# Two mixture tiles' gating chains and nine expert units placed between the last attention scores

## The edit

- Nine expert units (before: four) and the whole chain of the second mixture tile stand between the last scores.
- Writing the inverse ("send") is an item of its own. The first is put after the last sums of an earlier query tile; the load of the second tile's denominators comes right behind the loads of the first tile, one query tile earlier than before.
- The first chain uses banks 4 and 5 with its turns in 6 and 7; the second uses 6 and 7; the first sixteen units alternate over banks 4 and 5. The sums of landmark rows begin in bank 7 without the former product with zeros.
- Early buffers change places in SBUF (pb behind kb1), and the first exponential also waits for the stores of v of seven tiles.

```diff
+EARLY = 9
+TURN, EP, LP = 2, 4, 7
...
     for p in range(NT + 1):
-        more = p + 1 < NT
-        if more:
-            order.append(("mix", "in", p + 1))
+        more = 0 < p < NT - 1
+        if more or p == 0:
+            ahead = max(p + 1, 2)
+            order += [("mix", "send", ahead), ("mix", "in", ahead)] if p != 1 else []
...
-            if p + 2 < NT and n == FINISH_HOT:
+            if 0 < p and p + 2 < NT and n == FINISH_HOT:
                 order.append(("mix", "den", p + 2))
...
-    put = {last[first - 1]: [("mix", "weights")], last[first + 1]: [("mix", "den", 0)], last[first + 3]: [("mix", "in", 0)],
-           last[first + 4]: [("mix", "den", 1)]}
+    put = {last[first - 1]: [("mix", "weights")], last[first + 1]: [("mix", "den", 0)], last[first + 2]: [("mix", "send", 0)],
+           last[first + 3]: [("mix", "in", 0), ("mix", "den", 1)]}
     scores = [i for i, st in enumerate(order) if st[0] == "s" and i > ends]
-    early = [("mix", "in", 1)] + [("mix", "e", 0, n) for n in range(E // 2)]
-    for item, at in zip(start_items(0) + early, (2, 8, 28, 36, 40, 44, 56, 64, 74, 80, 96, 112, 128)):
+    early = [("mix", "e", 0, n) for n in range(EARLY)]
+    for item, at in ([(("mix", "send", 1), 4), (("mix", "in", 1), 12), (("mix", "den", 2), 20)] + list(zip(start_items(0), (6, 9, 20, 25, 28, 31, 37, 42))) +
+                     list(zip(start_items(1), (52, 56, 68, 73, 76, 79, 85, 90))) +
+                     [(x, 47 + 11 * n) for n, x in enumerate(early)]):
         put.setdefault(scores[at], []).append(item)
...
+    def start_bank(self, p):
+
+        return (4, 6)[p] if p < 2 else 0
+
     def turn_bank(self, p):
-        return 6 if p == 0 else 2
+        return 6 if p < 2 else TURN
+
+    def unit_bank(self, u):
+
+        return EP + (u % 2 if u < UNITS else u % EBANKS)
...
+        elif kind == "send":
+            sp.wait_ge(sem["inv"], p + 1)
+            sp.dma_start(scr.r[MIX_ORDER[p]], self.inv[:]).then_inc(sem["r_out"], 16)
         elif kind == "in":
             i = MIX_ORDER[p]
-            sp.wait_ge(sem["inv"], p + 1)
-            sp.dma_start(scr.r[i], self.inv[:]).then_inc(sem["r_out"], 16)
             sp.wait_ge(sem["r_out"], 16 * (p + 1))
...
                         if u == 0:
                             act.wait_ge(sem["p3"], 4 * NT)
+                            act.wait_ge(sem["v_out"], 16 * (NT - 1))
...
-            k.pb, k.kb1 = eb("pb", [P, PSLOTS, G, T]), eb("kb1", [P, G, N], BF16)
+            k.kb1, k.pb = eb("kb1", [P, G, N], BF16), eb("pb", [P, PSLOTS, G, T])
```

More of the change, by code:

```diff
@@ L459 @@
 EBANKS = 3
-EP, LP = 4, 7
+EARLY = 9
+TURN, EP, LP = 2, 4, 7
 MIX_NAMES = ["d_in", "inv", "r_out", "den_in", "o_in", "xc_in", "m_dve", "m_pool", "on", "o_ps", "m_var", "m_rstd", "off", "m_xn",
@@ L533, in __init__, with unit_before @@
         self.gt, self.hot, self.inv = low("gt", [E, T]), low("hot", [P, SUB, M]), low("inv_den", [H, T])
+    def start_bank(self, p):
+        return (4, 6)[p] if p < 2 else 0
     def half(self, p, s):
-        return self.ps[:, (4 if p == 0 else 0) + s // 2, (s % 2) * D:(s % 2 + 1) * D]
-    def logit_bank(self, p):
-        return 4 if p == 0 else 0
+        return self.ps[:, self.start_bank(p) + s // 2, (s % 2) * D:(s % 2 + 1) * D]
     def turn_bank(self, p):
-        return 6 if p == 0 else 2
+        return 6 if p < 2 else TURN
+    def unit_bank(self, u):
+        return EP + (u % 2 if u < UNITS else u % EBANKS)
+    def unit_before(self, u):
+        return max([w for w in range(max(0, u - EBANKS), u) if self.unit_bank(w) == self.unit_bank(u)], default=None)
     def sync(self, sp, item, stored):
@@ L585, in tensor @@
                 pe.wait_ge(sem["biased"], SUB * p)
-            if p == 1:
+            if p == 2:
                 pe.wait_ge(sem["out_sb"], len(ORDER))
@@ L598, in tensor @@
             pe.wait_ge(sem["tn"], p + 1)
-            if p == 0:
-                pe.wait_ge(self.wsem["zero"], 1)
-                pe.matmul(ps[0:M, LP, 0:D], self.hot[:, 0, :], self.hot[:].rearrange("p s m -> p (s m)"), start=True, stop=True)
             for s in range(SUB):
                 for c in range(DC):
-                    mm = pe.matmul(ps[:, self.logit_bank(p), s * E:(s + 1) * E], self.xt[p % 2][:, c, s * P:(s + 1) * P], k.gate_w[:, c, :],
+                    mm = pe.matmul(ps[:, self.start_bank(p), s * E:(s + 1) * E], self.xt[p % 2][:, c, s * P:(s + 1) * P], k.gate_w[:, c, :],
                                    start=(c == 0), stop=(c == DC - 1))
@@ L609, in tensor @@
             for s in range(SUB):
-                mm = pe.transpose(ps[0:E, self.logit_bank(p) + 1, s * P:(s + 1) * P], self.gate[:, p % 2, s, :], k.ident[:, :])
+                mm = pe.transpose(ps[0:E, self.start_bank(p) + 1, s * P:(s + 1) * P], self.gate[:, p % 2, s, :], k.ident[:, :])
             mm.then_inc(sem["gt_ps"], 1)
@@ L620, in tensor @@
             s, e = n // (E // 2), 2 * (n % (E // 2))
[L621 to L624, removed]
+            if n == 0:
+                pe.wait_ge(sem["biased"], SUB * (p + 1))
+            if self.unit_before(u) is not None:
+                pe.wait_ge(sem["e_used"], self.unit_before(u) + 1)
             for c in range(DC):
-                mm = pe.matmul(ps[:, EP + u % EBANKS, :], self.xt[p % 2][:, c, s * P:(s + 1) * P],
+                mm = pe.matmul(ps[:, self.unit_bank(u), :], self.xt[p % 2][:, c, s * P:(s + 1) * P],
                                self.we[:, c, e:e + 2, :].rearrange("p e n -> p (e n)"), start=(c == 0), stop=(c == DC - 1))
@@ L633, in tensor @@
                 pe.wait_ge(sem["tn"], min(p + 2, NT))
-            transpose_tile(pe, ps, self.turn_bank(1), self.fn, k.ident, sem["f_xn"], SUB * p, sem["f_ps"])
+            transpose_tile(pe, ps, TURN, self.fn, k.ident, sem["f_xn"], SUB * p, sem["f_ps"])
             pe.wait_ge(sem["hot"], p + 1)
+            if p == 0:
+                pe.wait_ge(sem["biased"], SUB * 2)
             for s in range(SUB):
-                mm = pe.matmul(ps[0:M, LP, 0:D], self.hot[:, s, :], self.fn[:, s, :], start=False, stop=True, skip_group_check=True)
+                mm = pe.matmul(ps[0:M, LP, 0:D], self.hot[:, s, :], self.fn[:, s, :], start=(p == 0 and s == 0), stop=True, skip_group_check=True)
             mm.then_inc(sem["l_ps"], 1)
@@ L644, in vector @@
         if kind == "den":
-            if p == 0:
-                dve.memset(self.hot[:], 0.0).then_inc(self.wsem["zero"], 1)
             dve.wait_ge(sem["d_in"], 16 * (p + 1))
@@ L658, in vector @@
             dve.wait_ge(sem["gl_ps"], p + 1)
-            ch.link(dve.tensor_tensor(lg[:], ps[:, self.logit_bank(p), 0:SUB * E].rearrange("p (s e) -> p s e", s=SUB),
+            ch.link(dve.tensor_tensor(lg[:], ps[:, self.start_bank(p), 0:SUB * E].rearrange("p (s e) -> p s e", s=SUB),
                                       bc(k.gate_b[:, :], 1, [P, SUB, E]), ALU.add))
@@ L689, in vector @@
             dve.wait_ge(sem["e_ps"], u + 1)
-            bank = ps[:, EP + u % EBANKS, :]
+            bank = ps[:, self.unit_bank(u), :]
             ch.link(dve.scalar_tensor_tensor(out=x1, in0=bank[:, 0:D], scalar=g[:, e:e + 1], in1=x1, op0=ALU.mult, op1=ALU.add))
@@ L735, in scalar @@
             act.wait_ge(sem["gt_ps"], p + 1)
-            act.activation(self.gt[:], ps[0:E, self.logit_bank(p) + 1, :], ACT.Copy).then_inc(sem["gt"], 1)
+            act.activation(self.gt[:], ps[0:E, self.start_bank(p) + 1, :], ACT.Copy).then_inc(sem["gt"], 1)
         elif kind == "fnorm":
@@ L744, in scalar @@
             act.wait_ge(sem["f_ps"], p + 1)
-            act.activation(k.xn3t[:, :, i * T:(i + 1) * T], ps[:, self.turn_bank(1):self.turn_bank(1) + DC, :], ACT.Copy).then_inc(sem["f_out"], 1)
+            act.activation(k.xn3t[:, :, i * T:(i + 1) * T], ps[:, TURN:TURN + DC, :], ACT.Copy).then_inc(sem["f_out"], 1)
 def attend(nc, io, k, ps, scr):
@@ L773, in attend @@
         wsem = stage_sems(ctx, nc, "projw", ["in_", "ones"])
-        msem = stage_sems(ctx, nc, "mixw", ["in_", "zero", "lt_ps", "lt"])
+        msem = stage_sems(ctx, nc, "mixw", ["in_", "lt_ps", "lt"])
         x, xn, xt, rest, w, qkp, v, pb = k.x, k.xn, k.xt, k.rest, k.w, k.qkp, k.v, k.pb
@@ L1774, in build @@
             eb = lambda n, shape, dt=F32: early.enter_context(nc.sbuf_tensor(n, shape, dt))
-            k.pb, k.kb1 = eb("pb", [P, PSLOTS, G, T]), eb("kb1", [P, G, N], BF16)
+            k.kb1, k.pb = eb("kb1", [P, G, N], BF16), eb("pb", [P, PSLOTS, G, T])
         with ExitStack() as early:
             eb = lambda n, shape, dt=F32: early.enter_context(nc.sbuf_tensor(n, shape, dt))
-            k.x, k.xn, k.xt = eb("x_a", [P, 2, SUB, D]), eb("xn_a", [P, SUB, D]), eb("xt_a", [P, 2, DC, T])
-            k.rest, k.w = eb("rest", [P, 4, T]), eb("w_qkv", [P, 3, DC, D])
-            k.qkp, k.v = eb("part", [P, 2, 2, 3, DC, T], BF16), eb("v_a", [P, 2, SUB, H, 2 * DH])
+            k.qkp, k.x = eb("part", [P, 2, 2, 3, DC, T], BF16), eb("x_a", [P, 2, SUB, D])
```

(2 more changed lines are left out.)

## The computation

```python
x = x + attention(layernorm(x))      # causal, 16 heads of 16, softmax(QK/4) V, then Wout
x = x + mixture(layernorm(x))        # 8 experts 256x256, top 2 by logits, softmax over the two
x = x + landmark_attention(layernorm(x))   # 64 landmarks, exp(-dist/T), solve
x = x + x @ sign(W).T
# mixture:
logits = x @ gate_w.T + gate_b
logits = where(in top 2, logits, -inf)
out = einsum('bseo,bse->bso', x @ expert_w + expert_b, softmax(logits))
```

## Where the time went without the edit

| What | Value |
|---|---|
| time, median of 3 | 2421.08 us (2416.88 to 2427.57) |
| profiled execution | 2416.76 us, its span 2415.0 us |
| TensorE (PE) busy | 2303.0 us, 95% |
| VectorE (DVE) busy | 1912.3 us, 79% |
| ScalarE (ACT) busy | 1431.1 us, 59% |
| 1600 to 1650 us: PE, DVE, ACT busy | 35.38, 6.45, 24.57 us; granted clock 0.80 |
| 1650 to 1700 us: PE, DVE, ACT busy | 45.70, 7.66, 34.71 us; granted clock 0.97 |
| 1700 to 1750 us: PE, DVE, ACT busy | 45.22, 22.80, 13.22 us; granted clock 0.97 |

### Profiler output for the unedited kernel

How to read it: one execution, slowest core, us unless ns; L and a number is a source line. 1 busy time by engine, 2 the same in 40 slices (tenths; PEclk the granted TensorE clock), 3 DMA queues, 4 the chain that set the end, 5 groups by cost and what they waited for, 6 DMA issues and landing times. The chain is left out here.

```text
span 2415.0 us, 37337 instructions
## 1 busy us (share of the span) xinstructions
PE 2303.0 (95%) x13148; PEld 984.2 (41%) x13148; DVE 1912.3 (79%) x4642; ACT 1431.1 (59%) x2820; POOL 275.8 (11%) x398
## 2 busy tenths in 40 slices
PE   5999999999999999999999999979999998999898
PEld 3533333333333333333333333323455554666354
DVE  4998999888898889999999898841376765788675
ACT  2426777777777777777777776757311111775553
POOL 4321000000000001000000000011111101000453
PEclk9979999999999999999999999989999998999999
DMA  5761200001100103100001000011111100000001
GB/s 158 251 191 45 66 24 23 12 1 34 34 18 19 43 12 101 43 23 12 12 12 51 1 6 6 6 32 37 37 34 48 34 21 1 1 1 2 1 27 44
DMA packets 93802, 91.99 MB, mean 38 GB/s; under 512 B 10528, under 2 KB 81072, under 8 KB 93616
## 3 DMA queue, kind: packets, MB, share of 16 engines
q1 hardware_dynamic: 93616, 89.62, 12.3%
HBM read 55.37 MB, written 33.82 MB: 37 GB/s over the span
## 5 line engine op out<-in xcount | busy, mean ns | idle before, releaser
L1050 ACT ACTIVATE pb<-ps 128x512 f32<-128x512 f32 (+3 forms) x2304 | 1086.3, 586 | 454.8 <-PE ps L988 452.9
L1098 DVE TENSOR_REDUCE mx<-ps 128x1 f32<-128x512 f32 x1792 | 1099.1, 682 | 104.8 <-PE ps L965 101.9
L988 PE MATMUL ps<-qb,kb 98*128 98x512 bf16 (+3 forms) x2304 | 805.0, 366 | 12.8 <-ACT pb L1050 7.3
L965 PE MATMUL ps<-kb,qb 96*128 96x512 bf16 (+3 forms) x2304 | 798.9, 369 | 17.5 <-DVE mx L1098 7.2
L1003 PE MATMUL ps<-pb,vb 128*32 128x512 f32 (+2 forms) x4608 | 516.9, 566 | 0.8 <-POOL pb L1139 0.8
L988 PEld LDWEIGHTS ps<-qb,kb 98*128 98x128 bf16 x2304 | 218.4, 97 | 414.0 <-ACT pb L1050 248.7
L965 PEld LDWEIGHTS ps<-kb,qb 96*128 96x128 bf16 x2304 | 219.1, 98 | 371.9 <-DVE mx L1098 156.3
L1103 DVE CUSTOM_DVE_ANT_0 masked<-ps,own_mask 128x384 bf16<-128x384 f32 (+3 forms) x512 | 225.2, 485 | 49.2 <-PE ps L965 48.3
L1139 POOL TENSOR_SCALAR_AFFINE_SELECT pb<-pb 128x512 f32<-128x512 f32 x128 | 81.2, 635 | 1424.2 <-ACT pb L1050 1424.2
L1003 PEld LDWEIGHTS ps<-pb,vb 128*32 128x32 f32 x4608 | 121.0, 110 | 233.7 <-issue 138.5
L626 PE MATMUL ps<-w_e,xt_c 128*128 128x512 f32 x256 | 117.4, 602 | 0.0
(11 more groups left out here) (261 smaller groups left out, 1785.7 us busy)
## 6 DMA issues: line engine op xcount, KB each, us to landing
qb<-q_parts SPq DMA_DIRECT2D x192, 64.0 KB, 2.6
kb<-k_parts SPq DMA_DIRECT2D x192, 64.0 KB, 2.9
v_ones<-v_a SPq DMA_DIRECT2D x8, 1024.0 KB, 5.8
vb<-v_ones SPq DMA_DIRECT2D x32, 256.0 KB, 3.5
attn_sums<-ob SPq DMA_DIRECT2D x32, 256.0 KB, 2.2
q_parts<-part SPq DMA_DIRECT2D x24, 256.0 KB, 3.6
k_parts<-part SPq DMA_DIRECT2D x24, 256.0 KB, 2.9
x_a<-in_L_attn_x SPq DMA_DIRECT2D x8, 512.0 KB, 4.6
```

The costliest lines, as they stand in the source:

```text
L965: pe.matmul(ps[:, bank, 0:wide], qb[0:KROWS, n % QSLOTS, j, s * P:(s + 1) * P], kb[g % 2][0:KROWS, j, b * T:b * T + wide], start=True, sto ...
L988: pe.matmul(ps[:, u % SSLOTS, o:T], kb[g % 2][0:SROWS, j, c * P:(c + 1) * P], qb[0:SROWS, n % QSLOTS, j, o:T], start=True, stop=True).then ...
L1050: act.activation(pb[:, q % PSLOTS, j, o:T], ps[:, u % SSLOTS, o:T], ACT.Exp).then_inc(sem["probs"], 1)
L1098: dve.tensor_reduce(to, ps[:, bank, 0:wide], AX, ALU.max).then_inc(sem["max_used"], 1)
```

## Expected

The prediction took TensorE to bound the changed stretch. It summed 4.9 us of longer stall less 2.4 and 3.4 us of gains to about -1 us, forecasting 2420 us, between 2409 and 2430.

## Timing with the edit

Change in run time: +0.35%.

The changed kernel takes 2428.9 us (median of 20 runs, 2422.86 to 2438.91) against 2420.34 us for the kernel before (20 runs): ratio 1.0035, 95% interval 1.0027 to 1.0043. It is about 8.6 us slower, where the prediction's sum had it about 1 us faster.

What follows compares the result with a forecast made beforehand.

Steps and rivals of the forecast that it cites:

- the prediction's sum: TensorE's waits in the changed stretch: 4.9 - 2.4 - 3.4, about -1 us, so slightly faster.
- the stall: TensorE's largest idle time before: 11.8 us before the first output projection, forecast to move to the last maxima's turning.
- the sum had 4.9: TensorE at the turning of the last maxima: about 17 us of stall in place of 11.8, about 4.9 us worse.
- The forecast of about 17 us: TensorE's stall at the last maxima's turning, with denominators landing near 1606 us and maxima combined near 1612.7.
- The rival by which the denominators land within 3 us: Queue: denominators land fast despite the loads, stall nearly goes, about 2408 us; chance of faster by over 0.5%: 0.2.
- nearly halve the stall: First projection: early send saving about 2 us and projection four scores later, taken alone, nearly halve 11.8 us.
- 2.4 us of the second tile's wait: TensorE in the later scores: the 2.4 us wait for the second tile's normalised rows counted as a gain.
- 3.4 us of the 7.3 us at the exponentials: TensorE in the later scores: 3.4 us less waiting for ScalarE, as some thirteen more items each give catch-up time.
- the stages behind keep their work: Stages behind the changed stretch: their work stays as it was; no gain or loss was put on them.
- the prediction put the clock at next to nothing: Clock after the longer stall: the lower clock takes little more or gives little back; no size given.

## Afterwards

### Why the prediction was wrong: the stall was found, the gains against it were not there

The main cause of the measured loss of 8.6 us (ratio 1.0035) is the new place of the second mixture tile's denominators: a 32 KB load right behind five loads of 1.5 MB together, with its reciprocal ahead of the attention's last four maxima in VectorE's order. Put after those maxima, with all else of the change kept, the kernel measured 0.9997 (0.9987 to 1.0006); put alone into the kernel before, 1.0033 (1.0021 to 1.0046). Put just ahead of the loads, with the reciprocal still ahead of the maxima, it measured 0.9985 (0.9974 to 0.9996). The part is enough for the loss, and without it there is none. It takes both places: with the load after the maxima the data still took 6.2 us to be there, behind the same loads, and nothing was lost.

**The stall moved, as forecast.** The prediction said that TensorE would no longer stop at the first projection but at the turning of the last maxima. It did: 14.1 us in place of 11.8, a loss of 2.3 us where the sum had 4.9. The forecast of about 17 us was too long, since it let the denominators land near 1606 us and they were there at 1603.84. In the kernel before with this part alone, where the inverse is still sent just ahead of the loads, the wait was 17.5 us. From the denominators' issue to the reciprocal's start 7.6 us passed behind the loads, and 2.25 us with the load just ahead of them. The Trainium skill, in "DMA: Bandwidth & Descriptors", section "Queues, rings and completion order", says that each DMA engine takes the descriptors of one ring in ring order. The two times agree with that.

The rival by which the denominators land within 3 us, the stall nearly goes and the time is about 2408 us did not come. Where the load was put ahead and its data were there in 2.25 us, TensorE still waited 5.61 us at the turning, and the kernel took 2417.62 us against 2421.25.

**What the part itself cost.** Measured against the kernel before, as the prediction's sum rightly did, the stall grew only from 11.8 to 14.1 us. But the rest of the change had already cut it: the prediction said that this, taken alone, would nearly halve the stall, and with the denominators after the maxima the wait for the first projection was 5.2 us. The early load therefore made the stall 8.9 us longer (14.1 less 5.2). About 1 us of that came back at the exponentials (13.4 in place of 14.4 us), and the first unit of the second tile started 7.3 us later (1755.7 against 1748.4), which is nearly all of the loss.

**The step that failed: "Against that I set about 2.4 us of the second tile's wait, and, by estimate, 3.4 us of the 7.3 us at the exponentials".** The prediction's reason was that some thirteen more items between the scores give ScalarE time to catch up. Neither gain came: the waits for exponentials grew from 7.3 to 13.4 us, 6.1 us more where 3.4 us less was forecast, and the 2.4 us, gone from their old place, came back among them. The prediction had seen the harm of the early load and priced it too high; it was wrong because it set 5.8 us of gains against it, where these waits together grew by 3.7 us (6.1 less 2.4). So the sum of about -1 us became 6.9 us of added waits. The 2.4 us wait for the second tile's normalised rows, before at 1729 us, behind the last scores and not among them as the prediction has it, became a wait of 3.20 us between the scores. ScalarE stood 2.00 us for GpSimd's offset, then normalised for 2.08 us, and TensorE waited meanwhile for exponentials to empty its score banks. In the same way the first tile's normalisation, three scores behind its projection instead of six, held TensorE 5.13 us where it was 2.52 before. These are the waits, first before, then after:

```profile
1622.49 1.09 PE L988 MATMUL ps<-qb,kb 98*128 98x512 bf16 x2 [2.52 <-ACT pb L1050]
...
1729.15 2.17 PE L139 MATMUL ps<-ident,xn_c 128*128 128x128 f32 x8 [2.40 <-ACT xn_c L131]
```

```profile
1628.56 0.61 PE L997 MATMUL ps<-qb,kb 98*128 98x512 bf16 x1 [5.13 <-ACT pb L1060]
...
1672.21 1.09 PE L997 MATMUL ps<-qb,kb 98*128 98x512 bf16 x2 [3.20 <-ACT pb L1060]
```

Without these two the waits for exponentials were 4.8 us before (7.3 less 2.52) and 5.1 us after (13.4 less 5.13 and 3.20): the items put between the scores gave nothing back. With the normalisation six scores later and the second tile's loads behind it, the 5.13 us fell to 2.04 us, with the denominators after the maxima.

ScalarE's chain at the first tile's normalisation in the changed kernel, with the second tile's in the last line (start and length in us):

```profile
1621.41 1.57 ACT L1060 ACTIVATE pb<-ps 128x512 f32<-128x512 f32 x3 [3.07 <-PE ps L997]
1625.95 2.07 ACT L131 ACTIVATE xn_c<-x_c,off_c,rstd_c 128x256 f32<-128x256 f32 x4 [2.97 <-POOL off_c L124]
1627.93 2.03 ACT L1060 ACTIVATE pb<-ps 128x512 f32<-128x512 f32 x4
...
1669.60 2.08 ACT L131 ACTIVATE xn_c<-x_d,off_c,rstd_c 128x256 f32<-128x256 f32 x4 [2.00 <-POOL off_c L124]
```

Between the first two groups of exponentials lie 2.97 us of waiting and 2.07 us of normalising; TensorE's wait of 5.13 us is about that sum.

**Where the gain of the change went.** With the denominators after the maxima, the sum of TensorE's waits in the stretch was 21.6 us against 22.6 us before. Of the 6.5 us won at the first projection (11.8 to 5.2) most were given back: 2.6 and 0.8 us at the two normalisations (5.13 against 2.52, 3.20 against 2.40), 1.3 us in the other waits for exponentials, 1.3 us at a unit that waited for its bank at the second tile's start. Moving five more units and a whole chain between the scores was worth little by itself: ratio 0.9997 (0.9987 to 1.0006) with the denominators after the maxima, 0.9985 (0.9974 to 0.9996) with them ahead of the loads.

**What the sum missed behind the stretch.** The prediction said that the stages behind keep their work. They do: TensorE was busy 266.7 us there after and 266.6 before. But the lag of 6.7 us at the second tile's first unit is 8.1 us at the last unit of the mixture stage (2027.8 against 2019.7 us); of these further 1.4 us, 1.3 are waits for gates (6.0 in place of 4.7 us). The part alone, with the mixture's own order unchanged, shows the same: 6.3 us there, 7.8 us at the end, gate waits of 6.3 us. And two kernels whose ratios lay below 1 (the denominators ahead of the loads, 0.9985; the denominators after the maxima with the first normalisation later and the second tile's loads behind it, 0.9979) had a lead at that first unit of 3.4 and 2.1 us, with gate waits of 7.1 and 6.9 us behind it, and none left at the last unit. Where the 4 us or so in their medians come from, these profiles do not show: their spans, 2415.4 and 2416.3 us, are not below the 2415.0 us of before. Behind the last unit the profiled executions took 395.3 us before, 393.3 us after and 396.6 us with the part alone; what makes them differ there stays open.

**The granted clock.** From 1600 to 1650 us it was 0.73 of full speed after and 0.80 before, from 1700 to 1750 us 0.90 and 0.97; the prediction put the clock at next to nothing. Up to the second tile's first unit the added waits (6.9 us) already come to the whole lag (6.7 us), so no cost of the clock shows there; runs that separate the two were not made.

### What to carry to other kernels

In a kernel where every engine follows one list, check each item's place on every engine and on the transfer queue at once: here a small load behind large ones, whose waiting instruction stood ahead of ready work on VectorE, held TensorE, which was not waiting for that data itself. To price one part of a change, compare with the kernel that has the rest of the change; the comparison with the kernel before gives only the sum. And before an item is set between other work, ask which engine stands for its slowest step; moving it later helps only if nothing that waits longer comes to stand ahead of it.

### What the runs showed that was not expected

The later normalisations alone, meant to free ScalarE, made the kernel slower by a further 10 us (2439.14 us, ratio 1.0083, against 2428.9 us, 1.0035), because the first came to stand behind a product that waited for its loads on GpSimd. With the denominators after the maxima and this order kept, the kernel took 2428.48 us (1.004). With the second tile's loads and product moved behind the first normalisation, and the second normalisation back at its place, it took 2416.71 us (0.9979).

The load of 32 KB took 2.1 us to land in the kernel before, where only a store of 256 KB was issued shortly ahead of it, and 7.6 us right behind 1.5 MB of loads.
